# Opening a tile of the last graph layer with the expert products of an earlier tile

## The diff under test

On TensorE, in the third layer, the router and `up(0)`, `up(1)`, `down(0)` of the experts' tile run at the start of a tile, ahead of `prepare_next` and of the first sums, in a new function `begin_experts`; the other products move up, and nothing is left behind the last sums. ScalarE's GELUs follow by one expert, and its square root stands behind two GELUs instead of ahead of them. VectorE takes up the products one expert earlier; its loads of the loop bounds go behind the first selection, and `activate` goes from ahead of part 0's work to behind part 1's. Layers 0 and 1 keep their order.

```diff
--- before.py
+++ after.py
@@ -586,28 +586,26 @@
 
                     if part == 0 and T is not None:
                         gelu(T, 0)
+                        gelu(T, 1)
                     if part == 1:
                         if done is not None:
                             store_tile(done)
                         if T is not None:
                             router_tanh(T)
+                        if T is not None:
+                            gelu(T, 2)
+                            gelu(T, 3)
                         if following is not None:
                             deviation(following)
-                        if T is not None:
-                            gelu(T, 1)
-                            gelu(T, 2)
                     if part == 2 and T is not None:
-                        gelu(T, 3)
                         gelu(T, 4)
+                        gelu(T, 5)
                     if part == 3 and T is not None:
                         weights_copy(T)
-                        gelu(T, 5)
                         gelu(T, 6)
-                    if part == 4:
-                        if T is not None:
-                            gelu(T, 7)
-                        if following is not None:
-                            to_features(following)
+                        gelu(T, 7)
+                    if part == 4 and following is not None:
+                        to_features(following)
                     if paired:
                         warm_exp()
 
@@ -923,17 +921,17 @@
                 if part == 1 and T is not None:
                     weights(T)
                     gather_expert(T, 0)
+                    gather_expert(T, 1)
                 if part == 2:
                     if following is not None:
                         normalise(following)
                     if T is not None:
-                        gather_expert(T, 1)
                         gather_expert(T, 2)
+                        gather_expert(T, 3)
                 if part == 3 and T is not None:
-                    gather_expert(T, 3)
                     gather_expert(T, 4)
+                    gather_expert(T, 5)
                 if part == 4 and T is not None:
-                    gather_expert(T, 5)
                     gather_expert(T, 6)
 
 
@@ -1114,12 +1112,18 @@
                     n_first = dve.snap(first + shift)
                     logits(T, first, n_first, first + 1, T, True)
                     messages(first, n_first)
-                    end1, end2, last, g_next, unshared = tile_slots(dve, T, (5, 10))
+                    if l + 1 < LAYERS:
+                        end1, end2, last, g_next, unshared = tile_slots(dve, T, (5, 10))
                     if previous is not None:
                         divide(previous, n_first)
                     select(first, n_first, tile_first[l])
+                    if l + 1 == LAYERS:
+                        end1, end2, last, g_next, unshared = tile_slots(dve, T, (5, 10))
                     if previous is not None:
-                        activate(previous)
+                        if l + 1 < LAYERS:
+                            activate(previous)
+                        else:
+                            dve.drain()
                         dve.sem_inc(std_taken, 1)
                         with dve.Fori(unshared, first + 2):
                             dve.sem_inc(slot_done[l], 1)
@@ -1191,6 +1195,8 @@
                             if part == 0 and done is not None:
                                 finish_tile(done)
                             experts(part, expert, following)
+                            if part == 1 and following is not None:
+                                activate(following)
 
                         pairs(T, following, after)
 
@@ -1310,27 +1316,33 @@
                                      start=(k == 0), stop=(k == HB - 1))
                 last.then_inc(f_y, 1)
 
+            def begin_experts(T):
+
+                route(T)
+                up(0)
+                up(1)
+                down(T, 0)
+
             def experts(part, T, following):
 
                 if part == 0 and T is not None:
-                    route(T)
-                    up(0)
-                    up(1)
-                    down(T, 0)
-                if part in (1, 2, 3) and T is not None:
-                    up(2 * part)
-                    down(T, 2 * part - 1)
+                    up(2)
+                    down(T, 1)
+                    up(3)
+                if part in (1, 2) and T is not None:
+                    down(T, 2 * part)
+                    up(2 * part + 2)
                     if part == 2:
                         turn_weights(T)
-                    up(2 * part + 1)
-                    down(T, 2 * part)
+                    down(T, 2 * part + 1)
+                    up(2 * part + 3)
+                if part == 3 and T is not None:
+                    down(T, 6)
+                    down(T, 7)
                 if part == 3 and following is not None:
                     if T is not None:
                         pe.wait_ge(f_wT, T + 1)
                     turn_next(following)
-                if part == 4 and T is not None:
-                    down(T, 7)
-
             for l in range(LAYERS):
 
                 pe.wait_ge(extremes, l + 1)
@@ -1372,11 +1384,13 @@
                                          start=opens and c == 0, stop=closes and c + 1 == CH)
                     last.then_inc(agg_done[l], 1)
 
-                def pairs(T, after):
+                def pairs(T, after, opening=None):
 
                     shift, first = tile_slots(pe, T, (3, 5))
                     m0 = pe.snap(first + AHEAD)
                     n0 = pe.snap(m0 + shift)
+                    if opening is not None:
+                        begin_experts(opening)
                     prepare_next(n0, T)
                     m1, m2, m3 = (pe.snap(v + AHEAD) for v in tile_slots(pe, T, (5, 8)))
                     pe.wait_ge(acc_free[l], T + 1)
@@ -1455,15 +1469,17 @@
                     project_last(NT - 1)
                 else:
                     def last_tile(T, expert, following):
-                        pairs(T, lambda part: experts(part, expert, following))
+                        pairs(T, lambda part: experts(part, expert, following), expert)
 
                     last_tile(0, None, None)
                     last_tile(1, None, 0)
                     last_tile(2, 0, 1)
                     with pe.Fori(3, NT) as T:
                         last_tile(T, T - 2, T - 1)
+                    begin_experts(NT - 2)
                     for part in range(5):
                         experts(part, NT - 2, NT - 1)
+                    begin_experts(NT - 1)
                     for part in range(5):
                         experts(part, NT - 1, None)
                 if l == 0:
```

## What the kernel has to compute

```python
def _gat_layer(x, W, al, ar, b, src, dst, apply_act):     # three times
    h = (x @ W).reshape(N_NODES, HEADS, HEAD_DIM)
    el, er = einsum('nhd,hd->nh', h, al), einsum('nhd,hd->nh', h, ar)
    e = leaky_relu(el[src] + er[dst], 0.2)
    ex = exp(e - segment_max(e, dst)[dst])
    a = ex / segment_sum(ex, dst)[dst]
    out = segment_sum(h[src] * a[:, :, None], dst) + b
...
def _L0_ffn_ref(x, gamma, beta, Wr, br, W1, b1, W2, b2):
    xn = layernorm(x) * gamma + beta
    logits = xn @ Wr + br
    top_vals, top_idx = top_k(logits, 2)
    w_full = one_hot(top_idx) weighted by softmax(top_vals)
    for e in range(8):
        h = gelu(xn @ W1[e] + b1[e])          # 256 -> 512
        y = y + (h @ W2[e] + b2[e]) * w_full[..., e, None]
...
xn = layernorm(x)
x = x + gnn(xn, src, dst) + linear_attention(xn)
x = x + ffn(layernorm(x))
```

## Baseline

| what | value |
|---|---|
| time, median of 3 runs | 7750.89 us (7730.96 to 7756.63) |
| profiled execution | 7725.92 us, span 7724.3 us |
| busy: TensorE matmul / weight load | 71% / 56% |
| busy: VectorE / ScalarE / GpSimd | 61% / 22% / 59% |
| mean granted TensorE clock | 0.883 of full speed |
| chain that ended last, by engine | TensorE 26%, issue 22%, GpSimd 22%, VectorE's queue 12%, VectorE 10% |

### Its profile

The page is one execution under the profiler, slowest core; times in us unless marked ns, Lnnn a source line. Parts: engine busy times, 40 slices in busy tenths (PEclk is TensorE's granted clock), DMA queues, the critical chain, the costliest instruction groups (busy, mean ns, idle before and its releaser), DMA issues.

```text
span 7724.3 us, 127199 instructions
## 1 busy us (share of the span) xinstructions
PE 5480.6 (71%) x27942; PEld 4333.2 (56%) x27943; DVE 4725.9 (61%) x10759; ACT 1701.9 (22%) x4763; POOL 4580.0 (59%) x4739
## 2 busy tenths in 40 slices
PE   4566666667675666666666656677888888888889
PEld 2444445555554444455555444466677777777778
DVE  5566666766665566677777765666555555545554
ACT  2000001111110000000000000133444444555554
POOL 0777777766555777777776657765554443333331
PEclk9788888887777778888998977899999999999999
DMA  5555555544444555555554445443333222222221
GB/s 201 142 142 145 144 145 149 146 133 123 123 114 106 142 143 141 143 142 147 145 139 132 136 108 139 136 126 110 102 95 90 78 81 74 75 71 67 69 64 35
DMA packets 500142, 916.15 MB, mean 119 GB/s; under 512 B 244609, under 2 KB 306825, under 8 KB 499978
## 3 DMA queue, kind: packets, MB, share of 16 engines
q0 software_dynamic: 227904, 681.63, 32.5%
q1 hardware_dynamic: 229578, 194.09, 8.6%
q10 hardware_dynamic: 42624, 40.02, 1.6%
HBM read 871.89 MB, written 43.49 MB: 119 GB/s over the span
## 4 chain that ended last, share of the span: by engine, by line
PE 26%; issue 22%; POOL 22%; DVEq 12%; DVE 10%; ACTq 3%; ACT 2%; DMA 2%; SPq 1%; POOLq 0%
POOL gat L391 22%; PE bank L1371 11%; PE bank L1298 7%; PE bank L1309 5%; DVEq L252 4%; DVE msg L1069 3%; DVEq L1057 2%; DMA gat<-table,meta 1%; DVE sel L1077 1%; DVE selT L1045 1%; DVEq L1095 1%; DVE lg L1056 1%; ACTq L252 1%; DVE lg L1061 1%; PE bank L1252 1%
## 5 line engine op out<-in xcount | busy, mean ns | idle before, releaser
L391 POOL DMA_INDIRECT gat<-table,meta x4716 | 4566.4, 968 | 2958.7 <-issue 1349.0
L1371 PE MATMUL bank<-msg,sel 128*128 x10560 | 3340.2, 470 | 1860.5 <-DVE sel L1077 1857.2
L1371 PEld LDWEIGHTS bank<-msg,sel 128*128 128x128 f32 x10560 | 2276.6, 226 | 2392.8 <-issue 1980.9
L1069 DVE SCALAR_TENSOR_TENSOR msg<-bank,gat 128x1056 f32 x1320 | 1659.5, 1257 | 805.8 <-ACT bank L524 792.4
L524 ACT ACTIVATE bank<-lg 128x32 f32<-128x32 f32 x1320 | 260.9, 198 | 4340.6 <-DVE lg L1063 4334.0
L1077 DVE TENSOR_TENSOR sel<-iota_t,meta 128x512 f32<-128x512 f32 x1320 | 902.0, 683 | 108.6 <-PE bank L1371 102.7
L1061 DVE TENSOR_TENSOR lg<-gat,lg 128x64 f32<-128x64 f32 x1320 | 299.0, 226 | 873.7 <-POOLq L398 687.7
L1298 PE MATMUL bank<-xT,w 128*128 128x128 f32 x6272 | 774.3, 278 | 0.0
L1298 PEld LDWEIGHTS bank<-xT,w 128*128 128x128 f32 x6272 | 757.1, 194 | 25.5 <-issue 10.7
L1309 PE MATMUL bank<-w,region 128*128 128x256 f32 x3136 | 746.9, 381 | 0.9 <-ACT region L481 0.9
L1056 DVE TENSOR_REDUCE lg<-bank 128x64 f32<-128x192 f32 x1320 | 467.2, 354 | 366.9 <-PE bank L1344 183.8
(11 more groups left out here) (208 smaller groups left out, 2212.6 us busy)
## 6 DMA issues: line engine op xcount, KB each, us to landing
dstb<-dst_lists SPq DMA_DIRECT2D x297, 512.0 KB
gat<-table,meta POOLq DMA_INDIRECT x4716
table<-hrow ACTq DMA_DIRECT2D x98, 140.0 KB, 1.9
w<-in_W SPq DMA_DIRECT2D x2, 4096.0 KB
table<-hrow SPq DMA_DIRECT2D x49, 140.0 KB, 1.8
region<-xnT_d ACTq DMA_DIRECT2D x50, 128.0 KB
region<-qT_d ACTq DMA_DIRECT2D x50, 128.0 KB
res<-in_x SPq DMA_DIRECT2D x1, 6272.0 KB, 25.7
```

What stands on the lines that cost most here:

```text
L391: pool.indirect_dma_start(gat[:, r, c, :], None, table[l], bass.IndirectOffsetOnAxis(meta[:, m, c, 0:1].bitcast(U32), 0)).then_inc(s_done, 16)
L1069: dve_v.scalar_tensor_tensor(msg[:, bass.ds(n % 2, 1), :, :].rearrange("p a c (h d) -> p (a c) h d", h=H), ex_p.unsqueeze(3).to_broadcast( ...
L1371: last = pe.matmul(acc[:, 0:MSG], sel[:, c, :], msg[:, bass.ds(m % 2, 1), c, :].rearrange("p a m -> p (a m)"), start=opens and c == 0, sto ...
```

## Forecast, written ahead of the run

TensorE was taken to bound the third layer, with about 8.3 us a tile to win at tile starts and 4.5 to 5 left after new waits; 41 x 4.6 = 190 us, 7750.9 - 190 = 7561 us; predicted 7560, range 7490 to 7680.

## Measured

The kernel now needs 3.8% less time.

The kernel after the change takes 7443.3 us (7442.3 to 7449.4, 4 runs) against 7742.2 us before (7731.0 to 7756.6): 299 us less, a ratio of 0.9616 with a 95% interval of 0.9603 to 0.9629. It is faster, as forecast, but by 299 us and not by 190, and it lies 47 us under the low end of the range (7490). The profiled execution has a span of 7440.6 us.

A forecast was written before the change was run, and what follows sets the result against it.

The forecast's parts named there:

- The limit and the two prices at the first sums: Third layer: TensorE sets the pace; each tile's first sums wait 4.49 us, then run 1.5 us slow (3.55 against 2.04).
- The parts behind the first sums stay with TensorE: Parts 1 to 3 of a tile should stay with TensorE, as ScalarE no longer needs a first product of the same part.
- The other side: TensorE stands at expert 0's second product until GELU ends, delaying VectorE's chain; 1 us a tile lost, about 7795 us; chance 0.06.
- The residual: Loss left per tile: 2 us for expert 0's second product awaiting GELU, 1.5 us for TensorE's register loads and smaller waits.
- the 8.3 that it found: At each third-layer tile's start on TensorE, about 8.3 us a tile is there to win.
- The count of tiles: 41 of 49 third-layer tiles counted as gaining 4.6 us each, as tiles with more slots have other waits that stay.
- The price of the pace: A tile's first sums on TensorE run at the slow pace, 3.55 us against 2.04, so 1.5 us more.
- VectorE's register loads: They held the division back by 1.4 us a tile (29.9 us in 22 tiles) and go behind the selection.
- The second wait: 1.49 us ahead of a tile's second sums; should go as residual and statistics leave the stretch between first and second sums.

## Afterwards

### Why the prediction had the cause right and the size wrong

The main cause of the 299 us: TensorE, which limits the third layer, stood idle ahead of every tile's first sums and then ran them at half pace, and the change puts 6.2 us of work that it had to do anyway into that time. With the opening alone, VectorE's moves undone, the kernel took 7492.6 us, 254 us less than before; with VectorE's moves alone 7712.5 us, 34 us less. TensorE's wait for the selection over the layer fell from 447.8 to 188.8 us, and a tile from 56.9 to 50.9 us in the mean.

What held, point by point:

- **The limit and the two prices at the first sums.** The wait of about 4.5 us and the slow pace (3.55 us against 2.04) were both there to win, and both went. The slow pace is the clock: in the stretch of the first sums, behind a stand of 4.4 us, the granted clock was 0.51, the lower of its two levels (1.2 GHz of 2.4), and after the change it is 1.00. The first line below is that stretch before, the second that after the change (stretch and length, busy us of TensorE's products and weight loads, VectorE, ScalarE and GpSimd, granted clock, DMA).

```profile
7223.80:7227.00 3.20, 3.13 (x7) 2.52 (x8) 2.10 (x7) 0.00 (x0) 0.44 (x1) 0.51 0.00 0
```

```profile
6957.60:6959.70 2.10, 2.08 (x10) 1.82 (x11) 1.07 (x3) 0.11 (x1) 0.94 (x1) 1.00 0.00 0
```

  Products of zeros in the wait, with nothing else moved, brought 95 us, and the first sums then ran in 2.04 us at a granted clock of 1.00, so idleness is what made them slow. The Trainium skill, "TensorE: Matmul & The Clock Gate", section "What's actually happening", says it in general: "the default state is throttled, and activity releases the throttle." The trace agrees, with the two clocks above.
- **The parts behind the first sums stay with TensorE, as forecast.** ScalarE's GELUs hardly wait for first products any more (374 us in 1000 us before, 31 after), and late in the layer TensorE is busy for 382 of 400 us.
- **The other side** that the prediction named, TensorE standing for the GELU so long that the whole chain comes later, was rightly put low: of that stand 0.7 us a tile is left.

What failed:

- **The residual.** The prediction took 3.5 us a tile off the 8.3 that it found (and went on with 4.6 us where that leaves 4.8): 2 us for expert 0's second product standing for its GELU, an estimate with no row behind it, and 1.5 us for register loads and smaller waits. The second figure was right late in the layer: 1.2 us for the selection, at later sums of the tile, and 0.36 of issue. The first was not: the wait is 0.7 us a tile. ScalarE takes up expert 0's GELU while TensorE still runs expert 1's first product, so most of the delay is covered. In the tile after the change whose first products run from 6951.09 to 6954.91 the GELUs start at 6953.97, behind their table load:

```profile
6953.97 2.18 ACT L481 ACTIVATE region<-bank,b 128x128 f32<-128x128 f32 x8
```

  This term was put 1.3 us a tile too high. Moving that product back behind the first sums changed the time by 5 us, to 7448.7: as first sums then wait 1.47 us for their selection, its place hardly matters.
- **The count of tiles.** 41 of 49 tiles were counted, on the ground that tiles with many slots have other waits. They have, but their start is the same as any other's: in the kernel before, the first sums waited 3.9 to 5.0 us in each of 47 tiles and the second about 1.5, after the change 0.4 at most and nothing. The first line is the first sums of an early tile before, the second the same tile's after:

```profile
5068.60 2.81 PE L1371 MATMUL bank<-msg,sel 128*128 x8 [4.04 <-DVE sel L1077]
```

```profile
5071.14 2.04 PE L1383 MATMUL bank<-msg,sel 128*128 x8 [0.35 <-issue]
```

  The gain is 289 us over 48 tiles, 6.0 us in the mean, and 5.5 in the first eight of them. With the measured residual, 8.3 - 0.7 - 1.56 = 6.04 us, and 48 x 6.04 = 290 us against the forecast 41 x 4.6 = 190. Of the difference, about 32 us are the count of tiles and 69 what was put as left of a tile.
- **The price of the pace.** The prediction took 1.5 us a tile, from the first sums alone. The products right behind them ran slow at first too in many tiles: from the start of a tile's first sums to the end of those products, 47 tiles took 443.1 us in the kernel before and 358.4 with zeros in the wait, 1.8 us a tile. So 1.5 was too low, as the 4.49 us of the tile that was read were too high (4.27 in the mean); that the sum above meets the 289 us so closely is in part luck, by such errors cancelling.
- **VectorE's register loads.** The prediction counted their move, 1.4 us a tile, among what clears TensorE's way, though no term of its sum hangs on it. With the loads alone put back the kernel took 7443.7 us, no change: once the opening covers the wait, the selection is ready before TensorE asks for it.
- **The second wait.** It was put down to the residual and statistics on VectorE. With VectorE's moves made and TensorE's order left as it was, the second sums waited the same 1.49 us. In the trace it hung on ScalarE: the second exponential came behind expert 0's GELU and a table load, and the GELU behind the first product that TensorE ran only after the first sums. The lines are from the tile before the change whose first sums ran at 7223.87: GELU, exponential, and the messages that wait for it.

```profile
7229.69 1.14 ACT L481 ACTIVATE region<-bank,b 128x128 f32<-128x128 f32 x4 [9.34 <-PE bank L1298]
...
7232.30 0.18 ACT L524 ACTIVATE bank<-lg 128x32 f32<-128x32 f32 x1
...
7232.70 1.26 DVE L1069 SCALAR_TENSOR_TENSOR msg<-bank,gat 128x1056 f32 x1 [2.30 <-ACT bank L524]
```

  The opening removes this too. With both VectorE moves undone a part of the second wait comes back, 0.5 us a tile, and the kernel takes 7492.6 us instead of 7443.3; as the loads alone cost nothing, this comes with the statistics, which were not put back by themselves.

The pace mostly goes with the wait, and this makes the gain larger than the work moved. With only the router and expert 0's first product ahead, the first sums of the tile read waited 3.24 us and ran in 3.56 us (3.03 and 3.19 in the mean), and the kernel took 7612.4 us. With expert 1's first product ahead as well, 1.8 us of work, they waited 1.3 us in the mean, ran in 2.04, and the kernel took 7448.7 us: 164 us less, 3.4 us a tile. Expert 0's second product brought only the last 5.

### What to carry to other kernels

Where the limiting engine waits at the same place of every tile for a chain through other engines, look for work that it has to do anyway and that needs nothing of that chain, and put it there; size it by the wait, since here the piece of TensorE's work that closed most of the gap also kept the clock, and 1.8 us of work brought 3.4. Take the new waits from when the other engine can start, beside what the limiting engine is still doing, and not from the length of the other engine's whole chain. What a move on an engine that isn't the limit is worth depends on which waits are left: VectorE's earlier selection shortened the first wait by 1.5 us a tile without the opening and brought nothing with it, and the statistics did nothing to the second wait without the opening and brought it back by 0.5 us a tile when they were undone with it.

### What was not expected of the hardware

- Products of zeros in TensorE's idle time, which compute nothing, made the kernel 95 us faster, about 85 of them by the pace of the first sums and of the products behind them.
- The first of the five register loads in which VectorE reads a tile's loop bounds takes 1.18 to 1.20 us in 36 of 47 tiles of the third layer and 0.60 us in every fourth, in the same tiles in the kernel before, after the change and in the run with zeros. So it goes by the tile, and not by what TensorE does at the same time; what in the tile sets it is not shown. The lines are from the chain of waits (start us, us, what), two tiles of the kernel before, then two of the run with zeros.

```profile
7072.89 0.60 DVEq L252
...
7219.40 1.18 DVEq L252
```

```profile
7016.36 0.60 DVEq L252
...
7062.10 1.18 DVEq L252
```
